# Attention's values and denominators in 64x64 tiles, in two rounds around a later group's scores

### Which function is being tuned?

```python
def attn(x, ...):                      # S = 2048, D = 1024, H = 16, hd = 64
    qkv = x @ W_w.T + W_b
    q, k, v = heads(qkv)
    attn = q @ k^T / sqrt(1024)        # causal: later keys are -inf
    attn = attn + bias[rel_idx]        # relative position bias, one table per head
    w = softmax(attn)
    y = x + (w @ v) @ proj_w.T + proj_b
    return layernorm(y) * ln_g + ln_b

x = x + layernorm(attn(layernorm(x), ...))
x = x + layernorm(ffn(layernorm(x), ...))   # gate, up, down with ternary weights, INNER = 4096
```

### Which lines change?

Values and denominators were sums over 128 key rows in tiles of 128x64. Now each is split by key rows into two halves of 64, and all matmuls of it are of 64x64 tiles, as the scores are. A first round of four matmuls takes one half of the keys for the values and the other half for the denominators; a second round takes the other halves. The scores of the group two later stand between the rounds (in the first group of a quarter, the first round stands between its products and its biases). A new semaphore `t_hf` is given by the first round and waited for ahead of the second. The last two groups keep the old form.

```diff
+        t_hf = sem("t_hf")
...
-            def scores(gg):
+            def dots(gg):
...
+            def biases(gg):
...
-            def weigh_values(gg):
+            def wait_weights(gg):
                 hp, qd, kt = GROUPS[gg]
-                n, j = columns(gg)
                 quarter = quarter_of(gg)
                 E.wait_ge(a_exp, gg + 1)
...
+            def weigh_half(gg, crossed, opens, closes):
+
+                hp, qd, kt = GROUPS[gg]
+                n, j = columns(gg)
+                for r in range(2):
+                    rows = slice(64 * r, 64 * r + 64)
+                    for s in range(2):
+                        cols = slice(64 * s, 64 * s + 64)
+                        if (r == 0) != crossed:
+                            mm = E.matmul(ps_o[cols, j:512], v_sb[rows, hp, kt, cols], p_sb[rows, gg % 3, s, 0:n],
+                                          start=opens, stop=closes)
+                        else:
+                            mm = E.matmul(ps_den[cols, j:512], ones_bf[rows, :], p_sb[rows, gg % 3, s, 0:n],
+                                          start=opens, stop=closes)
+                return mm
+
+            def weigh_whole(gg):
...
             for gg in range(NG + LAG):
-                if gg < NG:
-                    scores(gg)
-                if gg >= LAG:
-                    weigh_values(gg - LAG)
+                w = gg - LAG
+                if w < 0:
+                    dots(gg)
+                    biases(gg)
+                elif gg < NG:
+                    opens, closes = first_of_quarter(w), last_of_quarter(w)
+                    if opens:
+                        dots(gg)
+                        wait_weights(w)
+                        weigh_half(w, w % 2 == 1, True, False).then_inc(t_hf, 1)
+                        biases(gg)
+                    else:
+                        wait_weights(w)
+                        weigh_half(w, w % 2 == 1, False, False).then_inc(t_hf, 1)
+                        dots(gg)
+                        biases(gg)
+                    E.wait_ge(t_hf, w + 1)
+                    weigh_half(w, w % 2 == 0, False, closes).then_inc(t_pv, 1)
+                else:
+                    weigh_whole(w)
+                if w >= 0:
                     if gg - LAG in SMALL_AT:
```

More of the change, by code:

```diff
@@ L627, in scores @@
                 q0 = qd * 512 + j
-                b0 = q0 - kt * 128
                 if gg < 2:
@@ L642, in scores @@
                                  oT[64 * s:64 * s + 64, hp, q0:q0 + n], start=True, stop=False)
+            def biases(gg):
+                hp, qd, kt = GROUPS[gg]
+                n, j = columns(gg)
+                b0 = qd * 512 + j - kt * 128
                 for s in range(2):
@@ L660, in weigh_values @@
                         E.wait_ge(a_osb, quarter)
+            def weigh_half(gg, crossed, opens, closes):
+                hp, qd, kt = GROUPS[gg]
+                n, j = columns(gg)
+                for r in range(2):
[10 more added lines that the diff above has]
+            def weigh_whole(gg):
+                hp, qd, kt = GROUPS[gg]
+                n, j = columns(gg)
                 first, last = kt == 0, kt == 4 * qd + 3
+                wait_weights(gg)
                 for s in range(2):
```

### What does the profiler show before the change?

One profiled execution on the slowest core, in us unless ns is written; L12 is line 12 of the kernel. 1 busy time (PEld: TensorE's weight loads), 2 busy tenths in 40 slices (PEclk: granted clock), 3 DMA queues, 4 the chain that ended last, 5 costly groups with the idle time before them and its releaser, 6 DMA issues.

```text
span 1296.3 us, 23969 instructions; the slowest of 8 cores (1285.5 to 1296.3 us)
## 1 busy us (share of the span) xinstructions
PE 1217.2 (94%) x7997; PEld 498.4 (38%) x8070; DVE 806.5 (62%) x1141; ACT 603.7 (47%) x775; POOL 238.7 (18%) x354
## 2 busy tenths in 40 slices
PE   1999999999999999979999999999999999999994
PEld 0443333333323333234444444444444444444442
DVE  3565557699675766775576557557756665665532
ACT  1373888888788888813313331331233133223312
POOL 4331010111112111211112202221221122022001
PEclk9999999999999999989999999999999999999998
DMA  9999999977788888532565575556556564755555
GB/s 200 275 305 186 308 303 337 282 236 211 214 242 200 253 246 277 185 114 65 139 159 126 141 184 130 139 138 171 129 143 167 142 142 123 186 132 146 131 141 152
DMA packets 202968, 243.15 MB, mean 188 GB/s; under 512 B 92496, under 2 KB 166352, under 8 KB 202848
## 3 DMA queue, kind: packets, MB, share of 16 engines
q1 hardware_dynamic: 196272, 222.41, 60.8%
q0 software_dynamic: 5520, 14.99, 7.2%
q10 hardware_dynamic: 1056, 4.19, 1.0%
HBM read 212.38 MB, written 16.91 MB: 177 GB/s over the span
## 4 chain that ended last, share of the span: by engine, by line
PE 53%; DMA 27%; DVE 12%; issue 5%; ACT 1%; SPq 1%; POOL 1%; DVEq 0%; POOLq 0%; ACTq 0%
PE ps_g L707 15%; PE ps_u L710 15%; PE ps_dn L739 15%; DMA chunk<-wuT 9%; DMA chunk<-wdT 8%; DMA x_sb<-x 4%; PE ps_pj L675 3%; DVE stage L831 3%; DMA chunk<-wgT 3%; PE ps_v L591 2%; DVE wg_sb L831 2%; DMA chunk_more<-wuT 2%; PE ps_sm L607 1%; DVE wacc L800 1%; ACT gu_i L1171 1%
## 5 line engine op out<-in xcount | busy, mean ns | idle before, releaser
L1117 ACT ACTIVATE p_sb<-ps_s 128x1024 bf16<-128x1024 f32 (+1 forms) x320 | 280.0, 901 | 48.6 <-PE ps_s L645 38.6
L707 PE MATMUL ps_g<-wg_sb,xq_fm 128*128 128x512 fp8e4 x1024 | 243.6, 381 | 11.9 <-DMA xq_fm<-xq_tm 8.5
L710 PE MATMUL ps_u<-wu_sb,xq_fm 128*128 128x512 fp8e4 x1024 | 242.4, 380 | 0.0
L1165 ACT ACTIVATE g_act<-ps_g,rsg 128x512 bf16<-128x512 f32 x128 | 87.1, 682 | 299.3 <-PE ps_u L710 296.7
L739 PE MATMUL ps_dn<-wd_sb,gq_fm 128*128 128x512 fp8e4 x960 | 221.9, 379 | 1.0 <-ACT ob L1182 1.0
L926 DVE TENSOR_TENSOR gu<-g_act,ps_u 128x512 f32<-128x512 bf16 x128 | 87.5, 684 | 205.9 <-ACT g_act L1165 205.8
L707 PEld LDWEIGHTS ps_g<-wg_sb,xq_fm 128*128 128x128 bf16 x1024 | 99.7, 98 | 135.4 <-issue 18.5
L710 PEld LDWEIGHTS ps_u<-wu_sb,xq_fm 128*128 128x128 bf16 x1024 | 100.4, 98 | 121.5 <-issue 1.1
L739 PEld LDWEIGHTS ps_dn<-wd_sb,gq_fm 128*128 128x128 bf16 x960 | 93.9, 98 | 114.5 <-issue 1.5
L640 PE MATMUL ps_s<-oT,k_sb 64*64 64x512 bf16 (+3 forms) x1280 | 121.1, 367 | 5.4 <-DVE v_sb L786 1.8
L663 PE MATMUL ps_o<-p_sb,v_sb 128*64 128x512 bf16 (+3 forms) x640 | 119.8, 371 | 1.4 <-ACT osb L1124 1.3
(11 more groups left out here) (128 smaller groups left out, 1208.6 us busy)
## 6 DMA issues: line engine op xcount, KB each, us to landing
wd_sb<-wd_q SPq DMA_DIRECT2D x126, 512.0 KB, 4.5
chunk<-wuT SPq DMA_DIRECT2D x44, 512.0 KB, 6.1
chunk<-wdT SPq DMA_DIRECT2D x40, 512.0 KB, 6.0
chunk<-wgT SPq DMA_DIRECT2D x32, 512.0 KB, 10.5
chunk_more<-wdT SPq DMA_DIRECT2D x24, 512.0 KB, 19.0
chunk_more<-wuT SPq DMA_DIRECT2D x20, 512.0 KB, 21.1
x_sb<-x SPq DMA_DIRECT2D x16, 512.0 KB, 12.7
chunk_q<-wgT SPq DMA_DIRECT2D x16, 512.0 KB, 14.2
```

Source lines behind the costliest of these rows:

```text
L707: E.matmul(ps_g[k % 2][:], xq_fm[:, t % 2, kc, :], wg_sb[:, kc, k * 512:(k + 1) * 512], start=(kc == 0), stop=(kc == 7))
L710: mm = E.matmul(ps_u[k % 2][:], xq_fm[:, t % 2, kc, :], wu_sb[:, kc, k * 512:(k + 1) * 512], start=(kc == 0), stop=(kc == 7))
L1117: E.activation(p_sb[:, gg % 3, :, 0:n], ps_s[gg % 2][:, :, 0:n], AF.Exp, scale=1.0).then_inc(a_exp, 1)
L1165: E.activation(g_act[:, k % 2, :], ps_g[k % 2][:], AF.Silu, scale=rsg[:, t:t + 1]).then_inc(a_silu, 1)
```

### What were the times without the change?

| | |
|---|---|
| median of 3 runs | 1294.19 us (1292.26 to 1305.46) |
| the profiled execution: span of the slowest core | 1296.3 us |
| spans of the 8 cores in it | 1285.5 to 1296.3 us |
| TensorE (PE) busy | 1217.2 us, 94% |
| VectorE (DVE) busy | 806.5 us, 62% |
| ScalarE (ACT) busy | 603.7 us, 47% |
| share of the chain that ended last | PE 53%, DMA 27%, DVE 12%, issue 5%, ACT 1% |

### What was expected?

The prediction took VectorE's chain of weight-transfer waits to set the feed-forward start, so 30 to 40 us off attention become idle time and the sum on the path is 0: 1292 us, range 1283 to 1300.

### Did it help?

The kernel now needs 1.3% more time.

With the change the kernel takes 1312.03 us (median of 4 runs, 1308.9 to 1313.13) against 1293.22 us: ratio 1.0131, 95% interval 1.0097 to 1.0164. It is slower by 1.3%. (A ratio is estimated over single executions and need not equal the quotient of two medians, here 1.0145.) In some executions of these kernels the cores of one half of the chip run some per cent longer at a lower granted clock; the ratios leave these out, and the run with a fourth buffer, profiled in such an execution, is read on cores 4 to 7. In the profiled execution the spans of the cores are 1297.3 to 1309.4 us, where they were 1285.5 to 1296.3 us.

The account below looks back on a forecast made before the run.

Parts of the forecast that it names:

- The turns between tile shapes cost 0.15 us a group: TensorE in attention's full groups: all-64x64 tiles remove both shape turns, 0.15 us in each of 318 groups, at most 48 us.
- Attention gets 30 to 40 us shorter: Attention, 117 to 549 us: ScalarE nearly binds at 0.97 us per exponential, so 30 to 40 us go, ending near 515 us.
- The semaphore costs little: Between the two rounds in attention: the semaphore's round is over before its wait is reached, two passes later.
- Attention isn't on the path that sets the end: Start of feed-forward at 556.49 us: released by xq's transposed load behind VectorE's chain, not attention; sum on the path 0.
- A longer idle ahead of the feed-forward part may lengthen its first matmuls by 1 to 2 us: First eight feed-forward matmuls, 3.57 us after 7.68 us of idle against 1.73 us later: longer idle may add 1 to 2 us.

### Why was the prediction wrong?

The forecast was 1292 us with a range up to 1300; the kernel took 1312. It said: TensorE saves its turns between tile shapes, 30 to 40 us of attention, and as VectorE sets the start of the feed-forward part, the end doesn't move. Attention grew instead, from 431.2 to 446.7 us, and with that it set the end. (Two measures are used below. "Undisturbed" attention takes each distance between exponentials from the core on which it is smallest; "late places" are the distances that exceed the undisturbed ones of before by more than 0.6 us, and their sum is the excess.)

**The main cause is the order of the work.** The change puts a round of value matmuls between the end of an exponential and the next scores. TensorE works in order, so this round entered the loop scores, exponential, next scores but one: 1.03 us of exponential, 0.14 us to TensorE, three passes of 0.21 to 0.22 us instead of two and the way through the array, 2.17 us for two groups. That is all but the 2.22 us of before, so that the saved turns are used up. Where a quarter opens, the order costs more. The round that stands between products and biases is the opening group's, but these are the products and biases of the third group, two later, and its biases so stand behind a wait for ScalarE to take the last output. With the order alone, the third group's exponential starts 3.06 us after the one before, instead of 2.95 us, and the fourth's 1.11 us instead of 0.90 us; in the whole change it is 2.95 and 0.98 us. Two runs show the size. With this order alone, the tiles and the number of matmuls as before, the kernel took 1315.19 us, ratio 1.0145 (1.0087 to 1.0204), and attention 23 us more. With the tiles and the number of matmuls of the change but the order taken out of the loop (scores first, and a fourth buffer for the exponentials) it took 1291.61 us, ratio 0.9984. Out of 1.0131 this is again a factor of 1.0147, with whatever the fourth buffer gives by itself. Undisturbed attention was 429.2 us before, 451.9 us with the order alone, 430.8 us with the change, and 412.3 us with the order out of the loop. So the order cost 18 to 23 us and the tiles gave back 17 to 21 us: they cancel, and of the 15.5 us by which attention grew about 13 stand at late places, which are the second cause.

**The second cause is the number of instructions.** Eight matmuls instead of four per group, with a weight load each: TensorE's instructions come in blocks of 16 KB, 48 to 49 of them during attention instead of 37 to 38, one each 9.0 to 9.5 us instead of 11.3 to 11.7 us. At some block ends TensorE stood still for 0.6 to 3.4 us, at the same places on several or all cores. On core 6 seven of these stalls end at matmuls number 1114, 1340, 1570, 2027, 3401, 4089 and 4776, and the distances are 2, 2, 4, 12, 6 and 6 times 113 to 115. With the number of matmuls alone raised the kernel took 1303.4 us, ratio 1.0069 (1.0040 to 1.0098). That TensorE waits for its block is shown by the instruction queue's packets: 49 of the 79 stalls over 0.6 us end 1.0 to 1.9 us after one landed, none with the order alone, and they sum to 5.8 to 14.0 us by core. That the block is late because of the weight stream rests on one run: with the weight loads cut to a quarter, which computes with largely wrong weights, the stalls behind a packet fell from 49 to 13, the sum of late places from a mean of 13.3 to 2.9 us, and the one execution took 1298.11 us. Not all of the late time is such a stall: part of the rest is lower clock, as told below, and part is open. By the Trainium skill (Runtime: NRT & Kernel Launch, Instruction fetch mechanics) an engine's instructions are refilled in 16 KiB blocks, fetched ahead while the current one runs, and crossing a boundary is mostly hidden. The size agrees with the 80 packets of 16 KB here; hidden it was not, with 2.13 us of idle at one boundary.

The prediction step by step:

- *The turns between tile shapes cost 0.15 us a group.* They do go: passes start 0.21 to 0.22 us apart throughout. By the Trainium skill (TensorEngine Tiling (Array Packing), Key Properties) a change of the tiling mode drains TensorE; the trace of before agrees, with 0.31 to 0.32 us at a turn against 0.24 us without. But 30 to 40 us was too much even without the other two causes: with the order out of the loop and late places left aside, undisturbed attention went from 429.2 to 412.3 us, 17 us. In a full group ScalarE's exponentials bind at 0.98 us, where 1.11 us were needed, and the sum took all of 318 groups as full: where a quarter opens and ScalarE takes the output, the 2.95 us between two exponentials stayed 2.95 us.
- *Attention gets 30 to 40 us shorter.* This is the step that failed. The sum took TensorE's passes and ScalarE's exponentials as two separate rates. It never laid the loop through both, in which the moved round stands, and it gave eight matmuls in place of four no price. Beside the turns' gain there were two losses: the order, about 23 us by the run with it alone, and the late places, 9 to 23 us by core, of which 6 to 14 us are TensorE's stalls for instruction blocks.
- *The semaphore costs little.* Nothing shows a cost of its own: with the order alone, which has the semaphore too, the steady loop is 2.30 us where 2.27 us was worked out from passes alone. It was not tried by itself.
- *Attention isn't on the path that sets the end.* True for the slowest core of before, and with 7.5 us of room (its first gate matmul came 8.5 us after the last exponential, where 1.0 us is enough). On five of the eight cores before, the first gate matmul already started 1.0 us after the last exponential, with no idle time for xq, and on core 0 VectorE had waited 11.7 us for the first projection. One core's trace hid that attention was as long as the weight stream. After the change the gate follows the last exponential by 1.0 us on every core, at 558.7 to 572.7 us. The 20.5 us by which attention grew on core 4, less the 7.5 us of room and 2.7 us of earlier start, are the 10.3 us by which its first gate matmul came later (556.5 to 566.8 us).
- *A longer idle ahead of the feed-forward part may lengthen its first matmuls by 1 to 2 us.* That idle never came; from the first gate matmul to the end the cores take 738.7 us, before 738.8 us. Low clock came inside attention instead. On core 6, in the 10 us from 414 us, which hold a stall, TensorE's granted clock is 0.68, a mix of both levels (2.4 and 1.2 GHz), and seven matmuls of a projection took 3.19 us instead of 1.67 us. In sum the granted clock was at the lower level for 3.4 to 17.1 us of attention by core (mean 10.7), before for 0 to 6.8 us (mean 2.1). This adds to the spread between cores, attention of 442.5 to 455.4 us; what share it has was not separated.

### What carries over to other kernels?

Where two engines hand work to each other over double buffers, lay the loop through both before pricing a reordering: here a 0.21 us pass moved between the exponential and the next scores took back a saving of 0.15 us a group, though no engine was full. Splitting matmuls isn't free even where passes hide them: 16 matmuls a group instead of 12, next to transfers that kept the DMA engines at a share of 0.8 to 1.0, cost 0.7%. Where TensorE stands still for no reason that the profile names, compare the end of the stall with the packets of the instruction queue. And read the path on all cores, as the slack of the slowest core (7.5 us here) was no slack on five others.

### What did the runs show of the hardware?

In this kernel TensorE's instruction stream was held up, by the one run with small loads through the kernel's own transfers: with the DMA engines busy at a share of about 0.8 to 1.0, some of the blocks of 16 KB came late where they were used up in 9.0 to 9.5 us each in the mean, and TensorE stood still for 0.6 to 3.4 us (49 times on eight cores); where they lasted 11.3 to 11.7 us it did so twice, and 13 times where the blocks were used up as fast but the weight loads were cut to a quarter. It went on 1.0 to 1.9 us after the block had landed. With scores first and four buffers a block lasted 8.9 to 9.3 us and the late places took 15.7 to 20.3 us, but with scores first and three buffers they took 6.5 to 15.1 us, not more than in the change. Behind some of the stalls the clock was lower: on core 6 TensorE's granted clock averaged 0.64 from 478 to 482 us, after a stall from 475.6 to 478.3 us, on core 4 0.62 from 475 to 480 us, after one that ended at 472.7 us, and these two cores lost the most. At full level it is 2.4 GHz, at the lower one 1.2 GHz. And 64x64 tiles in two crossed rounds stream as densely as the scores do, 0.21 to 0.22 us a pass of four matmuls.
